# Reordering the routing prologue of a mixture-of-experts stage, and the scatters and paddings beside its tile loop

**Profiler page.** The page is one execution under the profiler, slowest core; times in us unless marked ns, Lnnn a source line. Parts: engine busy times, 40 slices in busy tenths (PEclk is TensorE's granted clock), DMA queues, the critical chain, the costliest instruction groups (busy, mean ns, idle before and its releaser), DMA issues.

```text
span 713.8 us, 15966 instructions
## 1 busy us (share of the span) xinstructions
PE 569.9 (80%) x3864; PEld 496.8 (70%) x3864; DVE 474.5 (66%) x1516; ACT 434.1 (61%) x1103; POOL 336.0 (47%) x394
## 2 busy tenths in 40 slices
PE   1745399999799967988988799868889998999800
PEld 1634399999799956666675567655589998998800
DVE  5636635645467589799879969787155765477646
ACT  3344166676566747666786676565386665787721
POOL 6257135530636304442672156074674577755613
PEclk9955589999999999999999899989899999999955
DMA  8512134422443200000010001020322233531051
GB/s 275 157 46 79 42 83 115 110 69 77 118 107 95 57 1 15 19 26 1 17 43 1 0 23 37 1 64 27 81 68 71 69 90 81 194 90 43 26 176 59
DMA packets 53672, 49.15 MB, mean 69 GB/s; under 512 B 9862, under 2 KB 45874, under 8 KB 53072
## 3 DMA queue, kind: packets, MB, share of 16 engines
q1 hardware_dynamic: 44736, 31.25, 15.9%
q0 software_dynamic: 8640, 16.87, 7.6%
q10 hardware_dynamic: 208, 0.02, 0.0%
HBM read 25.99 MB, written 23.02 MB: 69 GB/s over the span
## 4 chain that ended last, share of the span: by engine, by line
PE 57%; DVE 22%; ACT 6%; issue 6%; POOL 5%; DMA 2%; ACTq 0%; DVEq 0%; POOLq 0%; SPq 0%
PE banks L849 19%; PE banks L859 19%; DVE nb L1412 4%; POOL zb L438 4%; PE banks L928 4%; PE banks L827 2%; PE banks L842 2%; PE banks L783 2%; PE banks L785 2%; DVE scratch L1423 2%; PE banks L784 2%; DVE st_x L1074 2%; PE banks L818 2%; DVE st_r L1074 1%; ACT rowbuf L538 1%
## 5 line engine op out<-in xcount | busy, mean ns | idle before, releaser
L859 PE MATMUL banks<-blocks,scratch 128*128 x1248 | 166.6, 277 | 6.3 <-DVE scratch L1211 4.8
L849 PE MATMUL banks<-scratch 128*128 128x128 f32 x1248 | 168.3, 279 | 1.1 <-ACT scratch L581 0.7
L1211 DVE TENSOR_SCALAR scratch<-banks,blocks 128x128 f32<-128x128 f32 x312 | 95.0, 346 | 110.7 <-PE banks L849 99.7
L859 PEld LDWEIGHTS banks<-blocks,scratch 128*128 128x128 f32 x1248 | 152.6, 193 | 8.2 <-issue 8.2
L849 PEld LDWEIGHTS banks<-scratch 128*128 128x128 f32 x1248 | 154.1, 194 | 3.0 <-issue 2.5
L427 POOL DMA_INDIRECT rows<-rowbuf,slot x96 | 96.4, 1005 | 48.8 <-issue 39.6
L644 ACT ACTIVATE scratch<-banks,nb 128x1024 f32<-128x1024 f32 x64 | 71.3, 1115 | 67.9 <-DVE nb L1412 67.8
L575 ACT ACTIVATE scratch<-banks 128x128 f32<-128x128 f32 x156 | 43.4, 278 | 108.8 <-PE banks L842 105.2
L449 POOL DMA_INDIRECT results<-scratch x78 | 78.7, 1009 | 45.8 <-DVE scratch L1219 28.3
L588 ACT ACTIVATE scratch<-banks,blocks 128x128 f32<-128x128 f32 x312 | 97.0, 367 | 1.3 <-PE banks L849 1.1
L581 ACT ACTIVATE scratch<-blocks 128x512 f32 x156 | 97.4, 624 | 0.0
(11 more groups left out here) (179 smaller groups left out, 848.4 us busy)
## 6 DMA issues: line engine op xcount, KB each, us to landing
scratch<-rows SPq DMA_DIRECT2D x156, 64.5 KB, 1.8
yrows<-scratch SPq DMA_DIRECT2D x78, 64.0 KB, 1.9
rows<-padrows SPq DMA_DIRECT2D x34, 64.5 KB
x<-in_L_attn_x_dram SPq DMA_DIRECT2D x4, 512.0 KB, 5.8
scratch<-in_L_ffn_W_dram SPq DMA_DIRECT2D x1, 2048.0 KB, 19.4
out_dram<-x SPq DMA_DIRECT2D x4, 512.0 KB, 5.8
rows<-rowbuf,slot POOLq DMA_INDIRECT x96
results<-scratch POOLq DMA_INDIRECT x78, 2.4
```

The lines of the kernel that those rows point to most:

```text
L849: ins = pe.matmul(hT_at(T, c), staged(T, c), xT_of(T), start=True, stop=True)
L859: ins = pe.matmul(y_at(T), hT_of(T, c), blocks[:, W2_AT + c * D:][:, bass.ds(at, D)], start=(c == 0), stop=(c == FC - 1))
L1211: ins = dve.tensor_scalar(hT_of(T, c), hT_at(T, c), blocks[:, B1_AT + c:][:, bass.ds(at, 1)], 0.0, ALU.add, ALU.max)
```

**Timings so far.**

- median of 3 runs: 716.76 us (714.63 to 720.85)
- the profiled execution: 715.61 us, its span 713.8 us
- busy: PE, PEld, DVE, ACT, POOL: 80%, 70%, 66%, 61%, 47%
- chain that ended last: PE, DVE, ACT: 57%, 22%, 6%
- granted TensorE clock, mean of the span: 0.917

**Task.**

```python
# _L0_ffn_ref, with B=4, S=1024, D=128, F=512, E=8
logits = jnp.einsum('bsd,ed->bse', tgt, Wr) + br
top_v, top_i = jax.lax.top_k(logits, 2)
top_w = jax.nn.softmax(top_v, axis=-1)
router_w = jnp.sum(jax.nn.one_hot(top_i, n_exp, dtype=top_w.dtype) * top_w[..., None], axis=-2)
h = jax.nn.relu(jnp.einsum('bsd,efd->bsef', tgt, W1) + b1)
o = jnp.einsum('bsef,edf->bsed', h, W2) + b2
tgt2 = jnp.einsum('bsed,bse->bsd', o, router_w)
return _layer_norm(tgt + tgt2, gamma, beta)
...
# _L0_attn_ref: two softmax maps of q1 k1 and q2 k2, their difference
# diff = softmax(attn1) - lam_full * softmax(attn2), times v, then an RMS norm
...
x = x + 0.5 * _L0_ffn_ref(_layernorm(x), ...)
x = x + _L0_attn_ref(_layernorm(x), ...)
x = x + 0.5 * _L0_ffn_ref(_layernorm(x), ...)
```

**Patch.** In the prologue a batch's rows are made, turned and multiplied into logits while the batch before it is routed, so the logits alternate between two PSUM banks (5 and 7); the two sums for lambda move to bank 3, and the lambda and query-key copies on VectorE come one batch later. In the first tile loop, the scatters of batches 2 and 3 go out two per tile (tiles 0 to 15) where there was one per tile (tiles 0 to 31), and the paddings of group 1 are issued one per tile from tile 16 on where all eight were issued at tile 4.

```diff
--- before.py
+++ after.py
@@ -193,6 +193,10 @@
         row_places = [t.rearrange("p (j k r) -> p j k r", j=TB, k=2)
                       for t in (rowbuf[:, 0:TB * 2 * ROW], rowbuf[:, TB * 2 * ROW:], more_rows[:, 0:TB * 2 * ROW], more_rows[:, TB * 2 * ROW:])]
 
+        def route_bank(a):
+
+            return 5 if a < BATCHES and a % 2 else 7
+
         def rows_bank(a):
 
             return 6 if a < BATCHES else 7
@@ -348,8 +352,10 @@
             group_ready(0, 0)
             sp.wait_ge(wT_ps, 2 * E)
             for s in range(SLOTS):
-                if s == 4:
-                    pads(0, 1)
+                if s == RING:
+                    sp.wait_ge(counts_ready, 2)
+                if RING <= s < RING + E:
+                    pad(1, s - RING)
                 if s == GSLOTS:
                     group_ready(0, 1)
                 load(0, s)
@@ -464,8 +470,9 @@
                 scatter(0, b)
             for s in range(SLOTS):
                 wait_apart(pool, (y_sb, s + 1))
-                if s < 2 * PAIRS:
-                    scatter(0, GB + s // PAIRS, range(s % PAIRS, s % PAIRS + 1))
+                if s < PAIRS:
+                    i = 2 * s % PAIRS
+                    scatter(0, GB + s // TB, range(i, i + 2))
                 if s == GATHER_AT:
                     all_written(0)
                 if GATHER_AT <= s < GATHER_AT + TB:
@@ -716,23 +723,29 @@
                 if tiles[-1] == TB - 1:
                     ins.then_inc(scaled, 1)
 
-            def turned_rows(p, b, n):
-                make_rows(p, b, n)
-                for i in range(2):
-                    copy_tgtT(BATCHES * p + b, i)
-                copy_rows(p, b)
-
             act.wait_ge(masks_made, 1)
             act.activation(ss[:, :], nhalf[:, :], ACT.Identity)
             act.wait_ge(wr_ps, 1)
+            make_rows(0, 0, 0)
+            for i in range(2):
+                copy_tgtT(0, i)
             for b in range(BATCHES):
-                turned_rows(0, b, b)
-                gap(b)
+                following = b + 1 < BATCHES
+                if following:
+                    make_rows(0, b + 1, b + 1)
+                copy_rows(0, b)
+                if b == 0:
+                    gap(0)
+                if following:
+                    for i in range(2):
+                        copy_tgtT(b + 1, i)
+                if b:
+                    gap(b)
                 if b == 0:
                     weights(range(E))
                 if b == 1:
                     act.wait_ge(lam_ps, 1)
-                    act.activation(lame[:, :], bank(5, 0, 2), ACT.Exp).then_inc(lam_exp, 1)
+                    act.activation(lame[:, :], bank(3, 2 * D, 2 * D + 2), ACT.Exp).then_inc(lam_exp, 1)
             n = BATCHES + 1
             act.wait_ge(table_ready, 2)
             for s in range(-2, SLOTS):
@@ -820,9 +833,11 @@
 
             def logits(a):
                 pe.wait_ge(tgtT_sb, 2 * a + 2)
-                if a:
+                if a >= BATCHES:
                     pe.wait_ge(slots_ready, a)
-                lo = bank(7, 0, G).rearrange("p (e t) -> p e t", e=E)
+                elif a >= 2:
+                    pe.wait_ge(slots_ready, a - 1)
+                lo = bank(route_bank(a), 0, G).rearrange("p (e t) -> p e t", e=E)
                 for j in range(TB):
                     ins = pe.matmul(lo[:, :, j], tgtT[:, j * P:(j + 1) * P], wrT[:, :], start=True, stop=True)
                 ins.then_inc(logits_ps, 1)
@@ -831,8 +846,8 @@
 
                 pe.wait_ge(cnt_ready, a + 1)
                 pe.wait_ge(lg_read, a + 1)
-                pe.matmul(bank(7, 0, G), upper[:, :], cnt[:, :], start=True, stop=True)
-                pe.matmul(bank(7, G, 2 * G), ones[:, :], cnt[:, :], start=True, stop=True).then_inc(prefix_ps, 1)
+                pe.matmul(bank(route_bank(a), 0, G), upper[:, :], cnt[:, :], start=True, stop=True)
+                pe.matmul(bank(route_bank(a), G, 2 * G), ones[:, :], cnt[:, :], start=True, stop=True).then_inc(prefix_ps, 1)
 
             def turn_x(T):
                 r = T % RING
@@ -982,29 +997,35 @@
             pe.wait_ge(router_ready, 1)
             for i in range(2):
                 turn_rows(0, i)
+            logits(0)
             for b in range(BATCHES):
-                logits(b)
+                turned = b + 1 == BATCHES
+                if b and not turned:
+                    for i in range(2):
+                        turn_rows(b + 1, i)
                 prefix(b)
                 if b == 0:
+                    for i in range(2):
+                        turn_rows(1, i)
                     weights(range(E))
+                if not turned:
+                    logits(b + 1)
                 if b == 1:
                     pe.wait_ge(lam_in, 1)
-                    pe.matmul(bank(5, 0, 2), ones[:, :], lamp[:, :], start=True, stop=True).then_inc(lam_ps, 1)
+                    pe.wait_ge(w2_sb, E)
+                    pe.matmul(bank(3, 2 * D, 2 * D + 2), ones[:, :], lamp[:, :], start=True, stop=True).then_inc(lam_ps, 1)
                     pe.wait_ge(small_loaded, 16 * N_SMALL)
                     for m in range(4):
                         ins = pe.transpose(bank(4, m * D, (m + 1) * D), qkw[:, m * D:(m + 1) * D], ident[:, :])
                     ins.then_inc(qkT_ps, 1)
-                if b + 1 < BATCHES:
-                    for i in range(2):
-                        turn_rows(b + 1, i)
             pe.wait_ge(w1_sb, E)
             pe.wait_ge(w2_sb, E)
             pe.wait_ge(qkT_sb, 1)
+            pe.wait_ge(lam_exp, 1)
             for m in range(2):
                 ins = pe.matmul(bank(3, m * D, (m + 1) * D), qkwT[:, m * D:(m + 1) * D], qkwT[:, (2 + m) * D:(3 + m) * D], start=True, stop=True)
             ins.then_inc(M_ps, 1)
             pe.wait_ge(M_sb, 1)
-            pe.wait_ge(lam_exp, 1)
             pe.wait_ge(slots_ready, BATCHES)
             pe.wait_ge(table_ready, 2)
             for s in range(-2, SLOTS):
@@ -1094,7 +1115,7 @@
 
             def read_logits(a):
                 dve.wait_ge(logits_ps, a + 1)
-                dve.tensor_tensor(by_expert(lg), bank(7, 0, G).rearrange("p (e t) -> p e t", e=E), over_tiles(brb), ALU.add).then_inc(lg_read, 1)
+                dve.tensor_tensor(by_expert(lg), bank(route_bank(a), 0, G).rearrange("p (e t) -> p e t", e=E), over_tiles(brb), ALU.add).then_inc(lg_read, 1)
 
             def choose(a):
 
@@ -1130,11 +1151,11 @@
                 yield
 
                 dve.wait_ge(prefix_ps, a + 1)
-                totals = bank(7, G, 2 * G)
+                totals = bank(route_bank(a), G, 2 * G)
                 steps.then(dve.tensor_tensor_scan(run[:, :], segm[:, :], totals, 0.0, ALU.mult, ALU.add))
                 steps.then(dve.tensor_tensor(pos[:, :], run[:, :], totals, ALU.subtract))
                 yield
-                steps.then(dve.tensor_tensor(pos[:, :], pos[:, :], bank(7, 0, G), ALU.add))
+                steps.then(dve.tensor_tensor(pos[:, :], pos[:, :], bank(route_bank(a), 0, G), ALU.add))
                 steps.then(dve.tensor_tensor(by_expert(pos), by_expert(pos), over_tiles(carry), ALU.add))
                 yield
                 steps.then(dve.tensor_tensor(carry[:, :], carry[:, :], by_expert(run)[:, :, TB - 1], ALU.add))
@@ -1479,6 +1500,7 @@
                     weights(range(E))
                 if b == 1:
                     at_once(table(0))
+                if b == 2:
                     minus_lambda()
                     dve.wait_ge(qkT_ps, 1)
                     dve.tensor_copy(qkwT[:, :], bank(4)).then_inc(qkT_sb, 1)
```

**Predicted.** VectorE's serial routings and tables, with waits for logits, were taken to bound the prologue, and late gathers to stall the stage's merge and TensorE. 716.8 - 12 - 6.3 = 698.5 us, range 693 to 706.

**After the run.** Faster: a run takes 2.1% less time than it did.

The kernel after took 703.88 us as the median of ten runs (697.84 to 705.79); ten runs of the kernel before, beside them, had 717.91. The ratio is 0.9793, with a 95% interval of 0.9759 to 0.9826: about 14 us less. The profiled execution of the kernel after took 707.03 us (span 705.3), longer than any of the ten, and that of the kernel before 715.61, so the two profiles are only 8.6 us apart.

The account below looks back on a forecast made before the run.

Parts of the forecast that it names:

- The second gain: In the first expert stage: unheld SyncE lets gathers start at tile 40, recovering 6.3 of about 6.5 us TensorE loses.
- the case that the merge still waits: In the first expert stage: VectorE's merge still waits for the gathers, giving 705 us; likelier than the slower case.
- The term of the prologue: Ahead of the first expert stage: turning rows beside the previous routing moves the first transposition from 88.17 to 76, giving 12 us.
- Batch 1's logits: In the prologue: their read follows the weight transpositions and two turns, at about 42 in place of 45.35, 3.5 us earlier.
- From that read to batch 3's pass: In the prologue: 30.28 us lose waits of 2.84 and 6.93, leaving 20.5, plus 1 for prefixes waiting behind turns.
- the rows of group 0 would be loaded just in time: Before the first tile: scatters start about 2.5 us earlier, so loads begin near 73.5 and just arrive in time.
- The rival by which scatters and paddings would starve the tile loop: In the tile loop: a microsecond lost in some 30 tiles eats both gains, about 728 us; chance of slower 0.02.

**Why the direction and the size came out nearly as forecast, and which step failed.**

The forecast was 698.5 us, by two gains: 12 us from the prologue, 6.3 from closing a hole in TensorE's work beside the first merge. The kernel took 703.88. **The main cause of the measured 14 us is the prologue:** a batch's rows are turned beside the routing before it, VectorE no longer waits for the logits of batches 2 and 3 (2.84 and 6.93 us before), and the first tile starts at 74.34 us in place of 88.17. With the edits of the prologue alone the kernel took 708.65 us against 719.17, 10.5 us less, and the edits of the tile loop on top of them brought it to 703.88. The loop ends 13.5 us earlier (attention's preparation starts at 234.49 for 248.03), so the stage as a whole keeps what its start gained.

That 703.88 us lies inside the forecast range, 693 to 706, doesn't bear out the sum. The second gain came to nothing, and the time is the one that the forecast had named for the case that the merge still waits, 705.

The term of the prologue was mis-sized by 1.8 us, 13.8 in place of 12. Its mechanism was as forecast. Batch 1's logits were read at 39.76, not 42: with the turns moved ahead, they follow the weight transpositions at once, and their 16 matmuls took 1.85 us where they had taken 3.58 (windows of those stretches):

```profile
37.80:39.70 1.90, 1.90 (x19) 1.83 (x16) 0.78 (x2) 1.90 (x6) 1.29 (x3) 1.00 0.16 48
```

```profile
41.70:45.30 3.60, 3.56 (x16) 3.48 (x16) 0.00 (x0) 1.87 (x2) 2.71 (x3) 0.50 0.17 56
```

The first row is of the kernel after, the second of the kernel before; the last number but two is the granted clock, 1.00 against 0.50 (2.4 against 1.2 GHz). In the kernel before, TensorE had been busy for only 1.95 of the 6.7 us ahead of them, while the rows were made. From that read to batch 3's pass 21.9 us, 21.5 forecast. That the rows of group 0 would be loaded just in time was right as well: the first tile is released by its load, 0.2 us after VectorE's last step.

The step that failed is the second gain, 6.3 us for a hole in TensorE's work that would close because "SyncE isn't held, and the gathers start at tile 40". The first half is true. In the kernel before, SyncE stood still between 148.15 and 158.11 with the first load of group 1, until the last scatter had landed:

```profile
148.15 0.37 SPq L336 DMA_DIRECT2D yrows<-scratch  x1
158.11 0.33 SPq L331 DMA_DIRECT2D scratch<-rows  x1
158.55 0.36 SPq L336 DMA_DIRECT2D yrows<-scratch  x1
```

The store ahead of that was issued 3.9 us after its result (the start of VectorE's last step on the tile), the store behind it 12.4 us after. In the kernel after the scatters end at 122.02, nothing holds the loads of group 1, and the same two stores are 11.2 and 11.1 us late. So the second half doesn't follow: the stores are late before SyncE comes to that place. I had taken the hold for the only thing that delays the stores of the results, and given the paddings, now issued between loads and stores, no price. SyncE's timeline of the kernel after shows it:

```profile
89.08 0.37 SPq L340 DMA_DIRECT2D yrows<-scratch  x1
90.20 0.33 SPq L335 DMA_DIRECT2D scratch<-rows  x1
90.66 0.36 SPq L340 DMA_DIRECT2D yrows<-scratch  x1
91.78 0.36 SPq L319 DMA_DIRECT2D rows<-padrows  x1
92.95 0.82 SPq L335 DMA_DIRECT2D scratch<-rows  x1
93.89 0.36 SPq L340 DMA_DIRECT2D yrows<-scratch  x1
95.01 0.34 SPq L319 DMA_DIRECT2D rows<-padrows  x1
```

Without a padding, store follows store after some 1.6 us (89.08 to 90.66); with one, after 2.7 to 3.2 us (90.66 to 93.89 for the first; the mean of the eight is 2.9), and TensorE finishes a tile every 1.9 us. The store of tile 3 is issued 3.6 us after its result, that of tile 11, behind the last padding, 11.7 us after it, and that of tile 38 still 9.4 us. SyncE has almost no time to spare: with nothing between, load and store cost it some 1.6 us, with interruptions 1.8 on average, of the tile's 1.9. The gathers of the merge need all 39 stores of group 0. They start at 167.15, 4.4 us behind the issue of the last one (162.78), VectorE's merge waits 4.5 us for them, and TensorE loses 6.7 us, part of it in lower clock (0.67 from 180 to 190):

```profile
DVE sum_r L1260 <- DMA zb<-yrows,slot: 4.5, 1, 4.5
```

That the hole comes from SyncE's issue, and not from the gathers or their traffic, is shown by taking the issue off SyncE: with the eight paddings issued by GpSimd ahead of the loop, where it idled 12.9 us, the same bytes were written to the same rows, the store of tile 38 came 0.6 us after its result, the hole vanished and the kernel took 696.33 us, ratio 0.968 to the kernel before. The paddings were also written earlier there (issued from 70.56 to 78.57 in place of 91.78 to 112.28), and no run parts the engine from the time; that the time is lost in the issue, and not in the transfers, is read from the issue times above. And the hold that I had named is real too: with the scatters put back to one per tile on top of that, SyncE stood still from 131.84 to 144.72, VectorE waited 6.5 us, and the time was 703.12.

So the change took one delay away and put another in its place. In the kernel before the hold was the one that counted: all eight paddings at tile 4 made the first store 7.4 us late, but by tile 26 that had shrunk to 3.9. That the hole would have closed with the hold alone taken away there is worked out from this; no run has tried it. In the kernel after, spread over the loads of tiles 16 to 23 and on top of the 4.6 us by which the first store is now late, the paddings are not worked off in time. Without that late start they hardly hurt: with the loop edits put on the kernel before, the first store was 0.4 us late, that of tile 38 6.3, and VectorE waited 1.0 us. That the old hole and the new one are of nearly one size (6.5 and 6.7 us) is chance.

The loop edits still earn their place, by another way than I forecast. With the prologue alone, and the eight paddings left in one go at tile 4, the kernel took 708.65 us: they now fell into the running loop, and TensorE waited 5.3 us for tile 4. The merge waited 4.5 us there as it does in the kernel after, so the 4.8 us between the two are read as the work of the paddings' new place, not of the scatters; no run has put back only one of the two. On the kernel before, where SyncE had idle time ahead of the loop, the loop edits alone gave 5.5 us (713.65 against 719.17), most of it from the hole (VectorE waited 1.0 us for the gathers in place of 5.7). The earlier start of the tiles took that idle time away: SyncE's first load came only 3.8 us earlier (72.36 for 76.20), the first tile 13.8. The rival by which scatters and paddings would starve the tile loop did not come: from 90 to 170 us TensorE had 92 or 93 matmuls in each 10 us.

The Trainium skill, page "DMA: Bandwidth & Descriptors", section "Issuing engines are not separate DMA queues", says that starting DMAs on several engines saves only the sequencer's time to initiate them, "which is usually small relative to the DMA itself". The runs agree that it is the issue time that is saved (the lag of tile 38's store fell from 9.4 to 0.6 us), and differ on small: issued in one go, eight paddings take SyncE 8.09 us, about 1.0 us each, beside 1.8 us from a load's issue to its landing, and moving them to GpSimd was worth 6.5 us at the end of the loop.

What stays open: the 13.5 us at the end of the loop and the 14.0 of the medians agree, but the profiled executions (715.61 and 707.03 us) are only 8.6 apart, since from the end of the loop to the end of the span it was 470.8 us after and 465.8 before. Of the others, the kernel with the loop edits alone had 470.2, and the remaining three 465.6 to 466.6. In the two longer ones attention's first product started at a lower clock (0.77 us for a matmul that took 0.48 before; in the kernel after the granted clock was 0.79 in 235 to 240). That is a small part of the 5 us: the first eight matmuls of it took 3.4 us in the kernel after and 1.9 with the prologue alone. What sets the rest was not tried.

**What to carry to other kernels.**

Count the queue's own engine as an engine: for each pass of a steady loop add up the issue time of its loads, stores and extras, and compare it with the pass; where little is left over, a lag once taken on is worked off only slowly (here 2.3 of 11.7 us in 27 tiles), and an extra belongs on an engine that idles. When a stage starts earlier, look for work that was free only because it lay in the idle time ahead of it. And when an edit takes the cause of a wait away, ask what the same edit puts in its place: follow the lag of the stores from tile to tile, not only the last wait.

**What the runs showed of the hardware that was not expected.**

SyncE issues a load whose address it reads from a table in about 1.04 us (13 in 13.48 us), and now and then one issue takes 1 us longer (1.31 us at 117.34, where 0.36 is usual); over 27 pairs of load and store from tile 11 to 38 the kernel after took (162.78 - 113.90) / 27 = 1.81 us a pair, against 1.62 for the quickest, so a lag of 11.7 us shrank by only 2.3. GpSimd issues the same padding every 1.14 us (77.43 to 78.57), hardly slower than SyncE's eight in 8.09 us.
